# Second attention of a fused adaLN block: another grouping of the look-ahead score blocks, with one of them issued behind the probability products

## The edit

The causal attention is left as it was. In the second attention look 1 moves into the step of the turn: step 12 now has look 0, the turn and look 1, where look 1 is issued behind the step's products with V. All later looks go one forward, so that step 13 has the looks 2 and 3, and step 11 the looks 30 and 31. The order of the uses, and with it that of VectorE's work, stays.

```diff
     TURN = -1
     order = list(range(LPS // 2)) + [TURN] + list(range(LPS // 2, NL))
     due = [order[j * LPS:(j + 1) * LPS] for j in range(L)]
-    due[-1].append(order[-1])
+    if causal:
+        due[-1].append(order[-1])
+    else:
+        due = [order[:LPS + 1]] + [order[j * LPS + 1:(j + 1) * LPS + 1] for j in range(1, L)]
...
                     if s < L - 1 or more:
                         score(*ahead, 1)
-                    for v, m in soon[LPS - LPS // 4:]:
+                    for v, m in soon[LPS - LPS // 4:] if causal else ():
                         use(v, m)
                     pe.wait_ge(exp_done.sem, exp_done.at(u, GROUPS * (s + 1)))
...
                     mm.then_inc(pv_done.sem, 1)
+                    for v, m in () if causal else soon[LPS:]:
+                        use(v, m)
```

## The program it belongs to

```
h  = layernorm(x) * (1 + cb) + sb
Q, K, V = h @ q_w + q_b, h @ k_w + k_b, h @ v_w + v_b     # K and V: 16 heads of 8; of Q the first 8 of each 16
scores  = einsum('bhsk,bhtk->bhst', Q, K) / sqrt(8)
ao      = einsum('bhst,bhtv->bhsv', softmax(scores), V)   # 4 x 16 x 1024 x 1024 probabilities
mla_out = concat([ao, 0]) @ o_w + o_b
x = x + gb * (h + 0.3 * moe(mla_out))                     # 8 experts, top 2
```

## The kernel as it stood

| what | value |
|---|---|
| time, median of 3 runs | 1833.53 us (1831.79 to 1836.88) |
| the profiled execution: its own time | 1836.5 us |
| the profiled execution: its span | 1834.7 us |
| TensorE busy, share of the span | 1564.3 us, 85% |
| VectorE busy | 1387.9 us, 76% |
| ScalarE busy | 1146.4 us, 62% |
| look reductions L908, VectorE | 512, 600.8 us busy |
| granted TensorE clock from 1000 to 1040 us | 1.00 of 2.4 GHz |
| VectorE, TensorE, ScalarE busy from 1000 to 1040 us | 38.42, 37.76, 33.62 us |

### One profiled run, no edit

How to read it: one execution, slowest core, us unless ns; L and a number is a source line. 1 busy time by engine, 2 the same in 40 slices (tenths; PEclk the granted TensorE clock), 3 DMA queues, 4 the chain that set the end, 5 groups by cost and what they waited for, 6 DMA issues and landing times.

```text
span 1834.7 us, 32941 instructions
## 1 busy us (share of the span) xinstructions
PE 1564.3 (85%) x12240; PEld 711.5 (39%) x12240; DVE 1387.9 (76%) x2292; ACT 1146.4 (62%) x1730; POOL 266.3 (15%) x291
## 2 busy tenths in 40 slices
PE   6878999999999799589999999999998760799991
PEld 2333445454454477212222222222221410688880
DVE  5888888888887177899999999999993140455556
ACT  2552666666667444158888888888888400687880
POOL 2342310000000121000000000000000057244441
PEclk8885999999999899679999999999999786899995
DMA  3449652322321566311111111111101247377767
GB/s 116 124 122 302 194 131 53 77 65 60 76 51 23 154 208 192 105 42 28 30 30 41 37 28 28 31 30 30 29 8 56 76 165 291 126 250 243 248 216 289
DMA packets 195853, 202.04 MB, mean 110 GB/s; under 512 B 93730, under 2 KB 154168, under 8 KB 191732
## 3 DMA queue, kind: packets, MB, share of 16 engines
q1 hardware_dynamic: 174956, 164.74, 31.2%
q0 software_dynamic: 8768, 28.98, 4.3%
q10 hardware_dynamic: 11976, 6.26, 1.4%
HBM read 124.99 MB, written 74.39 MB: 109 GB/s over the span
## 4 chain that ended last, share of the span: by engine, by line
PE 24%; DVE 21%; issue 4%; POOL 3%; DMA 3%; ACT 2%; SPq 1%; ACTq 0%; POOLq 0%; DVEq 0%
DVE a_peak L908 19%; PE bank L1055 7%; PE bank L1012 5%; PE bank L2062 4%; POOL xs L1634 3%; PE bank L976 2%; DMA p_b<-b 2%; PE bank L2063 2%; ACT a_prob L877 1%; PE bank L2048 1%; PE bank L2049 1%; PE bank L2050 1%; ACT a_out L867 1%; DVE p_pair L2025 1%; DVE p_pair L2027 1%
## 5 line engine op out<-in xcount | busy, mean ns | idle before, releaser
L877 ACT ACTIVATE a_prob<-bank 128x512 f32<-128x512 f32 (+3 forms) x1152 | 822.4, 764 | 327.5 <-PE bank L1012 176.7
L908 DVE TENSOR_REDUCE a_peak<-bank 128x2 f32<-128x1024 f32 x512 | 600.8, 1218 | 26.5 <-PE bank L976 17.3
L1012 PE MATMUL bank<-a_Q,a_K 50*128 50x512 bf16 (+7 forms) x2560 | 493.9, 349 | 31.3 <-ACT a_prob L877 15.8
L976 PE MATMUL bank<-a_K,a_Q 48*128 48x512 bf16 (+3 forms) x1792 | 470.9, 377 | 51.0 <-DVE a_peak L908 27.7
L1055 PE MATMUL bank<-a_prob,a_V 128*9 128x512 f32 (+4 forms) x3584 | 431.1, 553 | 5.3 <-ACT a_out L867 3.8
L910 DVE TENSOR_REDUCE a_peak<-bank 128x1 f32<-128x512 f32 (+3 forms) x768 | 376.8, 550 | 65.4 <-PE bank L983 44.2
L1012 PEld LDWEIGHTS bank<-a_Q,a_K 50*128 50x128 bf16 (+1 forms) x2560 | 152.7, 94 | 391.6 <-ACT a_prob L877 310.5
L976 PEld LDWEIGHTS bank<-a_K,a_Q 48*128 48x128 bf16 x1792 | 112.6, 94 | 277.4 <-DVE a_peak L910 125.1
L2062 PE MATMUL bank<-p_weights,p_hidden 128*128 128x512 f32 x368 | 133.7, 396 | 0.1
L1926 POOL DMA_INDIRECT ys<-p_y,p_to x92 | 96.3, 1047 | 136.7 <-DVE p_y L2005 122.3
L983 PE MATMUL bank<-ident,mask_qk 64*128 64x64 bf16 x1024 | 107.1, 194 | 0.0
(11 more groups left out here) (233 smaller groups left out, 1476.5 us busy)
## 6 DMA issues: line engine op xcount, KB each, us to landing
p_weights<-wcat SPq DMA_DIRECT2D x23, 1536.0 KB
q<-p_part SPq DMA_DIRECT2D x24, 384.0 KB, 3.2
p_x<-in_L_attn_x SPq DMA_DIRECT2D x16, 512.0 KB, 6.1
wcat<-pre_cut POOLq DMA_DIRECT2D x8, 1024.0 KB, 6.1
p_pair<-ys SPq DMA_DIRECT2D x16, 512.0 KB, 10.5
a_Q<-q SPq DMA_DIRECT2D x96, 64.0 KB
a_Q<-q SPq DMA_DIRECT2D x32, 192.0 KB
a_K<-k SPq DMA_DIRECT2D x192, 32.0 KB
```

The lines of the kernel that those rows point to most:

```text
L877: act.activation(prob[s % 2][:, items[0]:items[-1] + 1, off:], scores[:, at:at + len(items), off:], ACT.Exp, scale=scale).then_inc(exp_don ...
L908: dve.tensor_reduce(peak[:, :, l, i, c], look[:, at:at + 2, 0:n], AX.X, ALU.max).then_inc(look_read.sem, 1)
L976: mm = pe.matmul(look[:, bank[r], 0:n], Q[g][0][rows, l, i * P:(i + 1) * P], K[g][0][rows, l % KL, c * TILE:c * TILE + n], start=True, sto ...
L1012: mm = pe.matmul(scores[:, bank[x], off:], K[g][e][rows, x // 2 % KL, kb * P:(kb + 1) * P], Q[g][e][rows, x // 2, t * TILE + off:(t + 1) * ...
```

## Measured

The edit hardly moved the run time (-0.31%).

| | before | after |
|---|---|---|
| time, median of 20 runs | 1834.03 us | 1830.51 us |
| range of the runs | 1829.89 to 1839.76 us | 1824.69 to 1835.83 us |
| ratio after/before | | 0.9969, 95% interval 0.9956 to 0.9982 |
| span of the profiled execution | 1834.7 us | 1824.9 us |
| one unit of the second attention, mean of 14 | 40.15 us | 39.85 us |

The kernel became faster by about 0.31%, 5.7 us by the ratio (3.3 to 8.1 us); the two medians differ by 3.5 us and the two means by 4.6 us. The spans of the two profiled executions differ by more, 9.8 us, but only part of that is the change. By VectorE's timeline the second attention took 689.3 us before (first fill at 749.32 us, first work of the next stage at 1438.64 us) and 684.9 us after (746.01 to 1430.91 us): 4.4 us.

A forecast was written before the change was run, and what follows sets the result against it. The prediction took VectorE to set the pace of the second attention, its work unchanged, so only idle time could be won: 15 x 0.21 = 3.2 us, 1833.5 - 3.2 = 1830.3 us, with a range of 1825 to 1837.

The forecast's parts named there:

- VectorE sets the pace: Second attention: a look's reduction takes about 1.19 us (9.56 for 8); VectorE idles only 12.3 us in 490 between them.
- The gap before look 1: VectorE's idle 0.46 us behind the turned tops: look 1's matmuls end after 0.39 us instead of 0.60, winning 0.21 us.
- These 0.21 us per turn are the whole gain: Second attention: 0.21 us for each of 15 turns that still have a unit to look for, 3.2 us in all.
- Step 11 without its third look: TensorE reaches step 11's products about one reduction earlier and ScalarE waits less; neither sets the pace, so counted as nothing.
- The strongest way to the other side: Step 13 waits at look 3; if look 4 is late by 0.46 us beyond the gain, 15 units cost 6.9 us: 1840.4 us.
- The two gaps of 0.26 us at the taking of the accumulator: VectorE's idle 0.26 us at each of two steps per unit: nothing to do with the turn's step, should stay.

## Looking back

### Why the prediction came out as it did

A look, here, is a pair of matmuls whose scores VectorE reduces for the next unit; it needs the place in PSUM that the use two before it had. The turn is the matmul that turns the tops once per unit, in step 12. The change moved one look out of step 11, so that step 13 has the looks 2 and 3, and put look 1 right behind the products with V of step 12, ahead of the score group that used to start with it.

The main cause of the measured gain of 0.31% (5.7 us by the ratio, 3.3 to 8.1) is that the steps 11 and 12 of each unit wait less for VectorE (in one turn 0.47 and 0.48 us before, 0 and 0.20 after), and that step 13, which got a wait instead, grew by less than they shrank: the steps 11, 12 and 13 took 3.29, 2.80 and 2.40 us before and 2.40, 2.56 and 3.23 us after (means over 14 turns), together 0.30 us less. So a unit of the second attention went from 40.15 to 39.85 us, and the stage from 689.3 to 684.9 us. It takes both parts of the change. With the new grouping alone (look 1 back behind the score group) a unit was 40.05 us, with the new order alone (three looks still in step 11) it was 40.37 us, longer than before, and with both 39.85 us. With look 1 ahead of the products, where it has to wait for VectorE, a unit was 40.05 us.

| | look 1 behind the score group | look 1 ahead of it |
|---|---|---|
| step 11 has three looks | 40.15 us (before) | 40.37 us |
| step 11 has two, look 3 in step 13 | 40.05 us | 39.85 us (after) |

There are two limits, and which one holds a step decides what an earlier look is worth. An ordinary step is held by a loop over two engines: a score group on TensorE, its exponential on ScalarE, the score group that needs the freed bank, the products with V, and the next step's first score group; 2.37 us, or 2.46 us in every third step, against 2 x 1.14 = 2.28 us for two reductions of VectorE. With the look ahead of that score group in every step, 14 of the 16 steps took 0.22 us more, about the 0.23 us by which the score group came later, and a unit took 42.96 us. A step in which TensorE must wait for VectorE before a look is held by VectorE instead, since TensorE issues in order and the score group and the products stand behind that look. Before, step 13 had the looks 1 and 2, and look 2 found its place free: it was held by the first loop. After, it has the looks 2 and 3, and look 3 needs look 1 to be reduced: TensorE stood 0.67 us for VectorE there. Only then does an earlier look 1 bring the products of step 13 forward: that step took 3.44 us with look 1 behind the score group and 3.23 us with look 1 ahead of it. By an estimate there is little left to win that way, though no run tried it: in the turn at 1029 us, and likewise in nine of the 14, ScalarE ends the last exponentials that these products need only 0.09 us ahead of them, at 1028.97 us against 1029.06:

```profile
1027.45 1.52 ACT L880 ACTIVATE a_prob<-bank 128x512 f32<-128x512 f32 x2 [0.74 <-PE bank L1015]
```

The Trainium skill, page "TensorE: Matmul & The Clock Gate", section "The mechanism", says that matmuls start and end strictly in program order; the traces agree, as no score group or product overtook a look that waited, for 0.67 us after or 0.89 us with the grouping alone.

Point by point:

- **VectorE sets the pace, at 1.19 us for a look's reduction, and idles only where the list of waits shows it.** This is the step that failed. The 1.19 us, from eight reductions in 9.56 us, were work and waiting together. Read one by one (below), the reductions of the kernel before start 1.14 us apart within a step, and ahead of the first one of the next step another 0.09 or 0.19 us pass, which a merged row doesn't show. Over 11 ordinary steps of a unit that is about 1.3 us, more than the 1.0 us per unit that the list of waits has (12.3 us in 490). With look 1 merely issued earlier, VectorE's idle time before it fell by 0.21 us and the unit rose by 0.22 us; with the first look of every step issued earlier, the kernel took 3.1% longer (2.3 to 4.0).
- **The gap before look 1 falls by 0.21 us, from 0.46 us, since its two matmuls then run together in 0.39 us instead of 0.60.** Right: 0.25 us after. The Trainium skill, on the same page and in the same section, says that matmuls on different groups of rows overlap; the trace agrees, with both halves of look 1 done 0.39 us after 1026.81 us, and 0.39 us is what the trace shows for a single matmul of a score group too.
- **These 0.21 us per turn are the whole gain, 3.2 us, and the time is 1830.3 us.** The median of 1830.5 us came within 0.2 us of it, but that is luck in good part: the median of the kernel before was itself 0.5 us higher in 20 runs than in the three that the forecast started from, the gain by the ratio is 5.7 us, with 3.2 us just outside its interval of 3.3 to 8.1, and the stage's own gain is 4.4 us. The 0.21 us count only since the new grouping makes look 1 decisive for step 13; from the grouping alone to both parts the unit fell by 0.20 us. Another 0.10 us per unit comes from the grouping itself. Of the 15 turns 14 lie in such units; the one ahead of them gave 0.1 us.
- **Step 11 without its third look: nothing to be counted, since TensorE and ScalarE don't set the pace.** Wrong. Step 11 became about 0.85 us shorter (3.32 to 2.47 us), step 12 0.28 us shorter and step 13 0.86 us longer (2.37 to 3.23 us), for one turn. The earlier look alone made a unit 0.22 us longer, and with step 11 rid of its third look the same earlier look made it 0.20 us shorter.
- **The strongest way to the other side, step 13 waiting at look 3 for look 1's reduction, 1840.4 us.** The wait is there, 0.67 us, but it is not a loss on top: step 11 no longer has the wait of 0.47 us ahead of its third look, and the turn in step 12 waits 0.20 us where it waited 0.48. Look 4 was not late; no idle time shows before it.
- **The two gaps of 0.26 us at the taking of the accumulator stay.** Right, 0.26 us each after.

The rows of the first point, four reductions out of the eight in 9.56 us of the kernel before, each read by itself; they start 1.14, 1.33 and 1.14 us apart:

```profile
1034.81 1.23 DVE L908 TENSOR_REDUCE a_peak<-bank 128x2 f32<-128x1024 f32 x1
1035.95 1.22 DVE L908 TENSOR_REDUCE a_peak<-bank 128x2 f32<-128x1024 f32 x1
1037.28 1.23 DVE L908 TENSOR_REDUCE a_peak<-bank 128x2 f32<-128x1024 f32 x1
1038.42 1.22 DVE L908 TENSOR_REDUCE a_peak<-bank 128x2 f32<-128x1024 f32 x1
```

What remains open: the ratio's centre, 5.7 us, is 1.3 us above the 4.4 us that the stage gained, well inside the interval, and no run here can say whether anything stands behind the difference. Nor does a run isolate where the 0.10 us of the grouping come from; the steps 11 to 13 show them as 0.89 and 0.24 us won in the steps 11 and 12 against 1.04 us lost in step 13 (means over 14 turns).

### What to carry to other kernels

An engine that is busy for 96% of a stretch (38.42 of 40 us here) need not set its pace. The Trainium skill, page "Perfetto Trace Analysis", section "Identifying the Most-Contended Engine", advises to take the engine of the highest occupancy first; here that would have misled, as filling an idle gap of VectorE, alone, made a unit 0.22 us longer: it delayed a score group for ScalarE by 0.23 us. Before counting a gap that a change closes, follow what the delayed instruction on the in-order engine releases, and ask for each step which wait comes last; and where a queue has one step with an extra wait, look for the step that has slack in another loop, since the same look was worth 1.13 us where it left (steps 11 and 12, 6.12 to 4.99 us) and cost 0.86 us where it came (step 13, 2.37 to 3.23 us).

### What the runs showed of the hardware that was not expected

Two consecutive reductions over 128x1024 in PSUM start 1.14 us apart though each is shown 1.23 us long, so that the records overlap, and a merged row divided by its count hides waits of 0.09 and 0.19 us between them. A swap of two neighbouring matmul groups of 0.4 us each, with the same work, moved the kernel by 3.1% (1.0312, 1.0228 to 1.0395) where it was made in each of the 16 steps of a unit.
